# Layer norms in a four-layer graph network: scaling and ReLU as one ScalarE pass per block of 128 columns

### What is the reference?

```python
def _layernorm(x, axis=-1, eps=1e-05):
    m = jnp.mean(x, axis=axis, keepdims=True)
    v = jnp.var(x, axis=axis, keepdims=True)
    return (x - m) / jnp.sqrt(v + eps)
...
    h = jnp.maximum(_layernorm(x, axis=-1), 0.0)
    x = x + _L0_gnn_ref(h, adj, ...)   # adj @ h, then an MLP of width 512 with an RMS norm and SiLU
    h = jnp.maximum(_layernorm(x, axis=-1), 0.0)
    x = x + _L1_gnn_ref(h, adj, ...)   # three products with adj / row sums, leaky ReLU
    h = jnp.maximum(_layernorm(x, axis=-1), 0.0)
    x = x + _L2_gnn_ref(h, adj > 0 as mask, ...)  # conv of 17 taps, Gaussian kernel times messages, GRU
    h = jnp.maximum(_layernorm(x, axis=-1), 0.0)
    x = x + _L3_gnn_ref(h, adj, ...)   # attention over edges
```

### Which lines change?

The scaling pass of DVE is gone in all four norms. In its place DVE computes, once per half, minus mean times rstd for 4 blocks in one instruction (nmr), and ACT runs one pass per block, Relu(x * rstd + nmr), with both factors read per partition. The first norm's ACT pass into the high part becomes a copy, the second norm's separate ReLU pass goes, and so does the 1024-column ReLU pass of the fourth norm (step q_h3), whose result ACT now writes into h3 directly. The subtractions for the low parts no longer apply the maximum. The table WHEN is another one, so the order of the steps within a round differs on every engine; its largest value is 937 where it was 900. The step of the first norm that scales now waits for the end of the graph before it (x2_ok).

```diff
--- before.py
+++ after.py
@@ -100,7 +100,7 @@
     q += [("q_gru", f, t) for f, t in ((0, 0), (0, 5), (0, 1), (0, 2), (1, 0), (0, 3), (1, 5), (1, 1), (1, 2), (0, 4), (1, 3), (1, 4))]
     q += [("q_x3", f) for f in range(2)]
     q += [("q_ln", 3, f, t) for t in range(2) for f in range(2)] + [("q_ht", 1, f, t) for f in range(2) for t in range(2)]
-    q += [("q_h3",)] + [("q_rep", f, t) for f in range(2) for t in range(2)]
+    q += [("q_rep", f, t) for f in range(2) for t in range(2)]
     q += [("q_att", 0, 0), ("q_att", 0, 1), ("q_att", 1, 0)]
     for s in range(NB + 2):
         i = s - 2
@@ -128,23 +128,23 @@
 
 ROUND = 400
 WHEN = [
-    0, 2, 50, 75, 96, 101, 124, 127, 132, 48, 78, 95, 133, 143, 237, 248, 261, 54, 79, 111, 131, 131, 154, 152,
...
-    795, 786, 775, 771, 800, 780, 776, 795, 782, 806, 810, 777, 800, 830, 815, 818, 835, 836, 826, 862, 856,
-    865, 875, 878, 900]
+    0, 0, 13, 48, 49, 100, 179, 215, 215, 102, 160, 191, 194, 200, 219, 263, 291, 30, 130, 143, 153, 188, 196,
...
+    804, 799, 792, 776, 817, 794, 790, 814, 808, 820, 829, 802, 814, 840, 820, 829, 849, 862, 837, 876, 874,
+    888, 888, 892, 937]
 assert len(WHEN) == len(CHAIN)
 BODY = [(WHEN[n] // ROUND,) + CHAIN[n] for n in sorted(range(len(CHAIN)), key=lambda n: (WHEN[n] % ROUND, -WHEN[n], n))]
 LAST = max(WHEN) // ROUND
@@ -255,6 +255,7 @@
 
         stat = [tile(f"stat{s}", [P, NB, 6], F32) for s in range(3)]
         mv = [tile(f"mv{s}", [P, NB, 2], F32) for s in range(3)]
+        nmr = [tile(f"nmr{s}", [P, NB], F32) for s in range(3)]
         ve = [tile(f"ve{s}", [P, NB], F32) for s in range(3)]
         rstd = [tile(f"rstd{s}", [P, NB], F32) for s in range(3)]
         ms = tile("ms", [P, NB], F32)
@@ -317,8 +318,7 @@
         adj_got = [sig(f"adj_got{k}", 16) for k in range(NB)]
         row_got = [sig(f"row_got{s}") for s in range(ROWS)]
         LN = [dict(stats=sig(f"ln{i}_stats", 2), mean=sig(f"ln{i}_mean", 2), var=sig(f"ln{i}_var", 2),
-                   rstd=sig(f"ln{i}_rstd", 2), scaled=sig(f"ln{i}_scaled", 2)) for i in range(4)]
-        h1_ok = sig("h1_ok", 2)
+                   rstd=sig(f"ln{i}_rstd", 2), shift=sig(f"ln{i}_shift", 2), scaled=sig(f"ln{i}_scaled", 2)) for i in range(4)]
         adj_hi_ok = sig("adj_hi_ok", NB); adj_lo_ok = sig("adj_lo_ok", NB); deg_added = sig("deg_added", 16 * NB)
 
         Y_H0, Y_AGG, Y_W3H, Y_HOP1, Y_HOP2 = range(0, 10, 2)
@@ -342,7 +342,7 @@
         c2_done = sig("c2_done", 2); xc_ok = sig("xc_ok", 2); xc_hi_ok = sig("xc_hi_ok", 2); xc_lo_ok = sig("xc_lo_ok", 2)
         gate_done = sig("gate_done", 2); gate_th = sig("gate_th", 2); gate_r = sig("gate_r", 2); gate_n_in = sig("gate_n_in", 2)
         gate_n = sig("gate_n", 2); gate_d = sig("gate_d", 2); gate_zd = sig("gate_zd", 2); gru_ok = sig("gru_ok", 2)
-        gru_turned = sig("gru_turned", 2); x3_ok = sig("x3_ok", 2); h3_ok = sig("h3_ok")
+        gru_turned = sig("gru_turned", 2); x3_ok = sig("x3_ok", 2)
         rep_done = sig("rep_done", 2); rep_ok = sig("rep_ok", 2)
         s2_sum = sig("s2_sum", NB); s2_ok = sig("s2_ok", NB); sum_ok = sig("sum_ok", NB); pre_ok = sig("pre_ok", NB)
         em_ok = sig("em_ok", NB); nmax_ok = sig("nmax_ok", NB); alpha_ok = sig("alpha_ok", NB); exp_ok = sig("exp_ok", NB); prow_ok = sig("prow_ok", NB)
@@ -484,16 +484,28 @@
                     act.activation(w_hi[:, HC:NW_IN, :], stage_w[:, HC:NW_IN, :], ACT.Copy).then_inc(wq_hi_ok.sem, 1)
 
             def ln(b, i, f, t):
-                if t != 2:
-                    return
-                if i == 0:
+                if t == 1:
+                    g, dst = max(i - 1, 0), (hrow, hrow, hq, h3)[i]
+                    act.wait_ge(*LN[i]["shift"].at(b, f + 1))
+                    if i == 0:
+                        act.wait_ge(*x2_ok.at(b, 0))
+                    if i == 1:
+                        act.wait_ge(*silu_ok.at(b, NB))
+                    if i == 2:
+                        act.wait_ge(*gru_turned.at(b, 0))
+                        act.wait_ge(*ht_turned.at(b, 0))
+                    if i == 3:
+                        act.wait_ge(*gate_done.at(b, 2))
+
+                    for j in range(f * HB, (f + 1) * HB):
+                        last = act.activation(dst[:, ks(j)], xb[b % XB][:, j, :], ACT.Relu, bias=nmr[g][:, j:j + 1], scale=rstd[g][:, j:j + 1])
+                    last.then_inc(LN[i]["scaled"].sem, 1)
+                if t == 2 and i == 0:
                     act.wait_ge(*LN[0]["scaled"].at(b, f + 1))
                     act.wait_ge(*prod_done.at(b, 0))
-                    act.activation(y_hi[:, fs(f)], hrow[:, fs(f)], ACT.Relu).then_inc(y_hi_ok.sem, 1)
-                if i == 1:
+                    act.activation(y_hi[:, fs(f)], hrow[:, fs(f)], ACT.Copy).then_inc(y_hi_ok.sem, 1)
+                if t == 2 and i == 1:
                     act.wait_ge(*LN[1]["scaled"].at(b, f + 1))
-                    act.activation(hrow[:, fs(f)], hrow[:, fs(f)], ACT.Relu).then_inc(h1_ok.sem, 1)
-                    act.wait_ge(*h1_ok.at(b, f + 1))
                     act.activation(y_hi[:, fs(f)], hrow[:, fs(f)], ACT.Identity, scale=c_("hop", HOPS)).then_inc(y_hi_ok.sem, 1)
 
             def p_adj(b, k):
@@ -545,7 +557,7 @@
                     if f == 0:
                         act.wait_ge(*(rep_done.at(b, 0) if n == 0 else gate_done.at(b, 2)))
                     bank = (early, late)[n][f]
-                    act.activation(ht_hi[:, fs(f)], bank, ACT.Relu).then_inc(ht_hi_ok.sem, 1)
+                    act.activation(ht_hi[:, fs(f)], bank, ACT.Copy).then_inc(ht_hi_ok.sem, 1)
 
             def q_s(b, f, t):
                 if t == 1:
@@ -619,11 +631,6 @@
                 if t == 3:
                     act.wait_ge(*gate_n_in.at(b, f + 1))
                     act.activation(g[:, 2, :], g[:, 2, :], ACT.Tanh, bias=c_("bih", 2)).then_inc(gate_n.sem, 1)
-
-            def q_h3(b):
-                act.wait_ge(*LN[3]["scaled"].at(b, 2))
-                act.wait_ge(*gate_done.at(b, 2))
-                act.activation(h3[:, :], hq[:, :], ACT.Relu).then_inc(h3_ok.sem, 1)
 
             def q_rep(b, f, t):
                 if t == 1:
@@ -654,9 +661,9 @@
                     act.wait_ge(*edge_done.at(b, n - 1))
                 act.activation(pt[:, n % 2, :], late[0], ACT.Copy).then_inc(pt_ok.sem, 1)
 
-            walk(act, dict(p_setup=p_setup, p_ln=ln, p_adj=p_adj, p_agg=p_agg, p_sq=p_sq, p_gate=p_gate, p_turn=p_turn,
+            walk(act, dict(p_setup=p_setup, p_ln=ln, q_ln=ln, p_adj=p_adj, p_agg=p_agg, p_sq=p_sq, p_gate=p_gate, p_turn=p_turn,
                            p_hop=p_hop, p_out=p_out, q_ht=q_ht, q_s=q_s, q_conv1=q_conv1, q_msg=q_msg, q_ker=q_ker,
-                           q_nmp=q_nmp, q_xc=q_xc, q_gru=q_gru, q_h3=q_h3, q_rep=q_rep, q_att=q_att, q_turn=q_turn))
+                           q_nmp=q_nmp, q_xc=q_xc, q_gru=q_gru, q_rep=q_rep, q_att=q_att, q_turn=q_turn))
 
         @block.vector
         def _(dve):
@@ -720,7 +727,7 @@
 
             def ln(b, i, f, t):
                 g, s = max(i - 1, 0), LN[i]
-                src, dst = xb[b % XB], hrow if i < 2 else hq
+                src = xb[b % XB]
                 half = range(f * HB, (f + 1) * HB)
                 if t == 0:
                     dve.wait_ge(*(x_in[b % XB].at(b // XB, 16) if i == 0 else (x1_ok, x2_ok, x3_ok)[i - 1].at(b, f + 1)))
@@ -735,19 +742,11 @@
                     dve.tensor_scalar(ve[g][:, hb(f)], mv[g][:, hb(f), 1], LN_EPS, None, ALU.add).then_inc(s["var"].sem, 1)
                 if t == 1:
                     dve.wait_ge(*s["rstd"].at(b, f + 1))
-                    if i == 2:
-                        dve.wait_ge(*h3_ok.at(b, 0))
-                        dve.wait_ge(*ht_turned.at(b, 0))
-                    if i == 3:
-                        dve.wait_ge(*gru_turned.at(b, f + 1))
-                    for j in half:
-                        last = dve.tensor_scalar(dst[:, ks(j)], src[:, j, :], mv[g][:, j, 0:1], rstd[g][:, j:j + 1],
-                                                 ALU.subtract, ALU.mult)
-                    last.then_inc(s["scaled"].sem, 1)
+                    dve.scalar_tensor_tensor(nmr[g][:, hb(f)], mv[g][:, hb(f), 0], -1.0, rstd[g][:, hb(f)],
+                                             ALU.mult, ALU.mult).then_inc(s["shift"].sem, 1)
                 if t == 2 and i == 0:
                     dve.wait_ge(*y_hi_ok.at(b, Y_H0 + f + 1))
-                    dve.scalar_tensor_tensor(y_lo[:, fs(f)], hrow[:, fs(f)], 0.0, y_hi[:, fs(f)],
-                                             ALU.max, ALU.subtract).then_inc(y_lo_ok.sem, 1)
+                    dve.tensor_tensor(y_lo[:, fs(f)], hrow[:, fs(f)], y_hi[:, fs(f)], ALU.subtract).then_inc(y_lo_ok.sem, 1)
                 if t == 2 and i == 1:
                     dve.wait_ge(*y_hi_ok.at(b, Y_W3H + f + 1))
                     dve.scalar_tensor_tensor(y_lo[:, fs(f)], hrow[:, fs(f)], c_("hop", HOPS), y_hi[:, fs(f)],
@@ -821,8 +820,7 @@
```

(7 more changed lines are left out.)

### What does the profiler show before the change?

One profiled execution on the slowest core, in us unless ns is written; L12 is line 12 of the kernel. 1 busy time (PEld: TensorE's weight loads), 2 busy tenths in 40 slices (PEclk: granted clock), 3 DMA queues, 4 the chain that ended last, 5 costly groups with the idle time before them and its releaser, 6 DMA issues.

```text
span 1591.8 us, 19720 instructions
## 1 busy us (share of the span) xinstructions
PE 1388.9 (87%) x7138; PEld 1113.5 (70%) x7138; DVE 1004.2 (63%) x2244; ACT 818.2 (51%) x1328; POOL 297.0 (19%) x369
## 2 busy tenths in 40 slices
PE   3687998999889997999889998899979998899937
PEld 3465677876678776876677776786768767787626
DVE  4545468674776647684686747766576846855255
ACT  3423347553565546563475536654375534745236
POOL 1202023020320213120230203211131202301010
PEclk9987999999999999999999999999999999999968
DMA  8204503154123712147122541227131561211202
GB/s 288 42 1 129 175 21 73 49 164 159 27 67 113 194 51 54 54 124 207 27 67 61 159 152 32 75 100 208 37 61 47 154 188 19 63 47 61 79 13 67
DMA packets 54593, 147.57 MB, mean 93 GB/s; under 512 B 4704, under 2 KB 21216, under 8 KB 54368
## 3 DMA queue, kind: packets, MB, share of 16 engines
q1 hardware_dynamic: 45280, 112.75, 21.1%
q0 software_dynamic: 9216, 33.56, 11.8%
HBM read 142.09 MB, written 4.19 MB: 92 GB/s over the span
## 4 chain that ended last, share of the span: by engine, by line
PE 65%; DVE 15%; ACT 10%; POOL 5%; issue 4%; DMA 1%; SPq 0%; DVEq 0%; ACTq 0%; POOLq 0%
PE acc_q L1098 7%; PE acc_p L924 7%; PE acc_p L926 7%; PE acc_p L925 7%; PE tr_q L924 6%; PE tr_q L925 6%; PE tr_q L926 6%; PE acc_q L1173 3%; DVE ub L784 3%; PE tr_q L933 3%; POOL rr L439 2%; PE tr_q L1091 2%; ACT ta L509 2%; DVE stat L728 2%; PE tr_p L933 2%
## 5 line engine op out<-in xcount | busy, mean ns | idle before, releaser
L924 PE MATMUL acc_p<-adj_hi,y_lo 128*128 128x512 f32 x512 | 209.5, 409 | 24.0 <-DVE adj_lo L758 24.0
L848 DVE TENSOR_TENSOR a_f<-a_f,row_in 128x512 f32<-128x512 f32 x128 | 88.6, 692 | 185.2 <-ACT a_f L594 185.2
L926 PE MATMUL acc_p<-adj_hi,y_hi 128*128 128x512 f32 x512 | 202.4, 395 | 0.0
L925 PE MATMUL acc_p<-adj_lo,y_hi 128*128 128x512 f32 x512 | 202.4, 395 | 0.0
L594 ACT ACTIVATE a_f<-tr_q 128x512 f32<-128x512 f32 x128 | 76.4, 597 | 207.0 <-PE tr_q L1091 207.0
L1173 PE MATMUL acc_q<-h,pt 128*128 128x128 f32 x1024 | 141.8, 285 | 3.3 <-ACT pt L655 2.0
L924 PE MATMUL tr_q<-c_hi,w_lo 128*128 128x512 f32 x272 | 138.7, 510 | 0.0
L1173 PEld LDWEIGHTS acc_q<-h,pt 128*128 128x128 f32 x1024 | 131.8, 201 | 5.0 <-ACT pt L655 2.2
L924 PEld LDWEIGHTS acc_p<-adj_hi,y_lo 128*128 128x128 f32 x512 | 98.6, 193 | 44.9 <-issue 25.6
L423 POOL TENSOR_TENSOR rstd<-ve,halves 128x4 f32<-128x4 f32 x64 | 77.5, 1211 | 279.6 <-DVE ve L735 279.6
L1098 PE MATMUL acc_q<-a_f,msg 128*128 128x512 f32 x256 | 128.5, 593 | 0.1
(11 more groups left out here) (233 smaller groups left out, 3202.1 us busy)
## 6 DMA issues: line engine op xcount, KB each, us to landing
dacc<-in_adj_t POOLq DMA_DIRECT2D x64, 512.0 KB, 5.6
adj_in<-in_adj_t SPq DMA_DIRECT2D x64, 512.0 KB, 6.7
row_in<-in_adj_t SPq DMA_DIRECT2D x64, 512.0 KB, 5.5
row_in<-in_adj SPq DMA_DIRECT2D x64, 512.0 KB, 3.5
xb<-in_x SPq DMA_DIRECT2D x8, 512.0 KB, 4.4
out<-xb SPq DMA_DIRECT2D x16, 256.0 KB, 2.6
stage_w<-in_wpack SPq DMA_DIRECT2D x1, 2112.0 KB, 12.3
stage_c<-in_cpack SPq DMA_DIRECT2D x1, 832.0 KB, 8.0
```

What stands on the lines that cost most here:

```text
L848: dve.tensor_tensor(a_f[:, s % SLOTS, :], a_f[:, s % SLOTS, :], row_in[:, slot, fs(s % 2)], ALU.mult).then_inc(a_m_ok.sem, 1)
L924: pe.matmul(dst, l_lo, r_hi, start=first, stop=False)
L925: pe.matmul(dst, l_hi, r_lo, start=False, stop=False)
L926: return pe.matmul(dst, l_hi, r_hi, start=False, stop=last)
```

### What were the times without the change?

| quantity | value |
|---|---|
| time, median of 3 | 1589.87 us (1589.02 to 1593.93) |
| the profiled execution's own time | 1593.64 us |
| its span, which the profile divides up | 1591.8 us |
| TensorE's mean granted clock, as a share of full speed | 0.96 |
| PE busy | 1388.9 us, 87% |
| DVE busy | 1004.2 us, 63% |
| ACT busy | 818.2 us, 51% |
| POOL busy | 297.0 us, 19% |
| chain that ended last | PE 65%, DVE 15%, ACT 10%, POOL 5%, issue 4%, DMA 1% |

### What was predicted before the run?

The prediction took TensorE as the limit, with short waits for helpers: 1589.9 us, less 13 on waits ending with DVE, plus 4 on waits ending with ACT, gives 1581 us, range 1563 to 1602.

### Faster or slower?

Change in run time: +1.9%.

The changed kernel takes 1620.8 us (1619.5 to 1622.1, 4 runs) where the kernel before, run on the same chip, takes 1590.2: a ratio of 1.0189, with a 95% interval of 1.0169 to 1.0208. It is slower by about 30 us.

The account below looks back on a forecast made before the run.

Parts of the forecast that it names:

- What bounds the kernel: Steady part: TensorE is the limit, busy 138.8 of 150 us; the rest is short waits for helpers, the largest on DVE.
- Prices: Norm scaling: ACT pass 0.30 to 0.40 us, 76 to 102 in sum, net 58 to 84 more; DVE loses 66 net.
- the norm's own latency hardly changes: Norms: four 0.34 us scaling passes become one small DVE instruction and four ACT passes of 0.30 to 0.40 us.
- what counts is queueing: Helper engines: DVE is the fuller helper, and its load moves to the emptier one, ACT.
- The relief of VectorE: Waits ending with DVE, roughly 130 us apart from the start: a tenth, 13 us, is taken away.
- several microseconds that the rows do not tell: New order of steps: can add or take this much; no term for it in the sum.
- The way to the other side: ACT's four-pass blocks delay copies TensorE awaits; 1 us on each of 16 gives 1606 us; slower by over 0.3%: 0.26.

### Why was the prediction wrong?

The prediction was 1581 us, a gain of 9, and the measured time is 1620.8, a loss of 30. The main cause: the norms' scaling, which had run on VectorE beside ScalarE's attention work, takes longer on ScalarE and for the third norm stood behind that work, at places where TensorE has nothing else to do. With only the norms moved, and the order of steps left as it was, the kernel took 1645.0 us, 55 more than before. TensorE's waits for the norms grew from 9.9 to 56.3 us: 13.3 for the second (none before), 22.2 for the third (5.3 before) and 20.8 for the fourth (4.6 before). The new order of steps in the diff then took 24 of the 55 us back.

The two parts of the diff do not add up, and the sign of the first hangs on the second. In the new order the kernel takes 1648.0 us with the norms left on VectorE, so there the same move gains 27 us.

- **What bounds the kernel.** TensorE is the limit, and the rest of the time is short waits for helpers. This held: 169 of 184 us per graph before, 171 of 188 after.
- **Prices.** The prediction took 0.30 to 0.40 us for one ScalarE pass and 76 to 102 us in sum. One pass alone takes 0.48 us, in a row they follow each other every 0.40, and the groups of the norm sum to 102 us; ScalarE's busy time rose by 81.3 us, within the forecast net of 58 to 84. VectorE was to lose 66 us net: in the former order it did (1004.2 to 937.5). With the new order it lost 54.8: the subtraction for the low part of adj grew from 1.25 to 1.59 us each, 21 us in sum, and the rest came out some 8 us shorter.
- **The step that failed** is "the norm's own latency hardly changes", and with it "what counts is queueing", counted as an average load. From the third norm's first statistics to TensorE's first transpose it took 4.97 us before and 7.48 with the norm on ScalarE in the same order. Of the 2.5 us, about 2.1 is the time for which scale and bias lay ready (at 907.54 us) until ScalarE came to them (at 909.64), behind an Exp and a copy, and eight passes take 3.19 us where VectorE's took 2.37. The prediction compared four passes with four passes and did not ask what each engine does at that moment.
- **In the changed kernel** that step misses by less. In the new order the same stretch takes 3.99 us with the norm on VectorE and 4.68 on ScalarE, which begins 0.04 us after the bias is ready. That is less than the 4.97 before, but TensorE comes to it sooner in the new order and waits 1.8 and 2.5 us for it. So of the 2.5 us per graph in the changed kernel 1.8 belong to the new order and 0.7 to the move. What part of its 30 us each wait stands for was not taken apart.
- **Length counts most where nothing hides it.** One pass of 512 columns in place of four of 128 norms three blocks of four with the first block's numbers, so it only serves to measure. With it the former order gained 39 us (1645.0 to 1606.0), the new order only 6 (1620.8 to 1615.1). In the new order TensorE does not wait for the second norm at all, and for the fourth only in the last graph, 5.7 us.
- **Not ScalarE's sum of work.** With the third norm alone back on VectorE the former order gained 15 us. Its wait went from 21.8 to 5.3 us, and the waits for the second and fourth stayed at 12.4 and 15.0. In the new order 48 us less of ScalarE's work gave back only 6. With the third norm's first half put ahead of the Exp and the copy on ScalarE no gain is shown (1640.9 us): the wait for the first half fell from 2.34 to 0.81 us, and one of 1.51 us for the second half came in its place.
- **The relief of VectorE.** The prediction took 13 us away from waits that end with VectorE. In the former order the two largest of them, for th and ub (tiles of the first layer's MLP), together went from 55.6 to 48.2 us, 7.4 less: real, but a seventh of what the move cost. In the new order, where such waits are long, it counts: moving the norms took 2.9 us off the wait for ub, 6.6 off prow (the attention's weights) and 6.2 off ht_lo (the low part of the turned norm).
- **The new order** was left out of the sum as several microseconds that the rows do not tell. It is a large term: with the norms on ScalarE it gains 24 us, with the norms left on VectorE it costs 58 (1648.0 us), so it is a repair for the moved norms and no gain of its own. It has a price that stays in the result: longer waits for ub (25.5 to 39.8) and prow (13.6 to 24.3).
- **The way to the other side** was named wrongly: the norm's passes would hold up the short copies behind them. With only the norms moved the wait for pt, one of those copies, was 12.8 us, where it was 12.5; the fall to 5.1 in the changed kernel comes with the new order (7.1 there with the norms on VectorE). In the former order it was the copies and the Exps that held up the third norm. The 16 blocks of passes that this way counted are a quarter of the 64 that there are.
- **The clock.** 15.0 of the 28.1 us are matmuls at the lower of the two levels, 1.2 in place of 2.4 GHz, for part of the time (mean 0.944 for 0.960), which the prediction did not count. In the changed kernel three stretches of 4 us around the first layer's MLP read (start and end, length, busy us of PE, PEld, DVE, ACT and POOL with their instructions, then the granted clock, the DMA share and GB/s):

```profile
824.00:828.00 4.00, 2.47 (x16) 2.12 (x16) 3.46 (x7) 3.58 (x8) 1.82 (x3) 1.00 0.22 43
828.00:832.00 4.00, 1.41 (x8) 1.11 (x8) 3.90 (x6) 3.34 (x7) 1.20 (x3) 0.90 0.00 0
832.00:836.00 4.00, 4.00 (x26) 3.90 (x25) 3.56 (x8) 3.74 (x7) 2.40 (x4) 0.67 0.58 155
```

TensorE was busy 2.47 and then 1.41 of 4 us, with waits of 1.6 us for ub, 1.4 for th and 1.2 for prow, and then the clock fell. Behind the 2.5 us wait for the third norm in the same round (896 to 904, busy 2.33 and 2.74 of 4 each) it stayed at 1.00. So the clock's share comes with these short waits rather than with the norm's, at least here. It fits that the new order with the norms on VectorE had the lowest clock, 0.938, and 28.9 us more of TensorE's busy time than before, while the moved norms in the former order had 11.6 more. Which part of the 15 us belongs to which wait was not separated.

On the price of a pass, the Trainium skill, page "ScalarE: Activation LUTs", section "What ACT_TABLE_LOAD costs", says that an ACTIVATE with immediate scale and bias takes 186 ns + 0.833 ns per column, that each per-partition pointer operand adds about 93 ns, and that instructions in a row overlap by about 93 ns. For 128 columns and two pointers an estimate from that page's figures is 479 ns by itself and 386 in a row; the traces agree, with 480 and 399 (3.19 us for 8).

The Trainium skill, page "Perfetto Trace Analysis", section "Optimizing Scalar/DVE Operations", says that grouping can improve throughput where an engine is saturated, and that breaking instructions up may let work be completed sooner where ScalarE or VectorE are not saturated but make others wait. ScalarE was at 55% in the former order with the new passes, and the measurement went the other way: one pass for four made TensorE's waits shorter and gained 39 us; in this kernel the signal to TensorE comes only with the last block of a half.

What stays open: why the new order costs so much with the former passes. Its waits show where (ub 42.7, prow 30.9, the last two norms 22.9 us), and TensorE was busy 28.9 us longer than before, but no run took its table apart. Nor is it shown where the last 14 to 16 us are that the former order with one pass per half still has over the kernel before; the remaining norm waits, 26 us in sum where they were 9.9, are the likely place. No run moved a single norm back in the new order.

### What carries over to other kernels?

Before a step is moved to the emptier engine, look in the timeline at what that engine does at the very moment the step is due, and what the limiting engine has left to do: two engines at 63% and 51% are no reason to move work that ran beside the other's. Count the chain from the last input to the first consumer, with the queue ahead and with each pass at its price for that engine and those operands. When a change comes with a new order of steps, time both crosswise: here the same move cost 55 us in one order and gained 27 in the other, and neither part could be judged from the whole.

### What did the runs show of the hardware that was not expected?

A ScalarE pass over 128 columns with scale and bias from a column each takes 480 ns, and one over 512 columns 802 to 816 ns: four small ones (1.64 us in a row) cost twice the large one. VectorE's pass over 128 columns with two such operands takes 342 ns, or some 0.3 us in a row. Two groups of VectorE instructions changed their time with the order of steps, with the same operands. The subtraction over 1024 columns for the low part of adj took 1.25 us on average in the former order and 1.59 in the new one, whichever engine did the norms. The norm's passes on VectorE for the first two norms took 395 ns on average in the former order and 344 in the new one. What ran beside them was not looked into.
